# Pair routing moved into the operand stage, and an output bias added in eight pieces

### What is the reference?

```python
xn = _layernorm(x, axis=-1)
x = x + _L3_attn_ref(xn, ...) + _L3_ffn_ref(xn, ...)
...
gate_logits = jnp.einsum('bsd,ed->bse', x, gate_w)              # 8 experts
topw, sel = jax.lax.top_k(gate_logits, 2)
topw = jax.nn.softmax(topw.astype(jnp.float32), axis=1)         # over the positions, for each of the two ranks
for e in range(8):
    c = jnp.sum(jnp.where(sf == e, wf, 0.0), axis=1)
    lo_up   = 2.0 * (xt @ up_A[e].T @ up_B[e].T)
    lo_gate = 2.0 * (xt @ gate_A[e].T @ gate_B[e].T)
    ch = c[:, None] * silu(base_up + lo_up) * (base_gate + lo_gate)
    ...
```

### Which lines change?

The routing of pairs becomes a class of five methods, called from inside the operand stage: the router's matmuls before the projection of tile 2, the vector work in five parts behind the tiles 2 to 6 and a sixth part behind the last tile, the exponential at step 4, the two reductions on GpSimd behind its tiles 3 and 4, and the transposes and copies behind the last two tiles. The memory of the routing is laid behind the operand stage's scratch. The bias is added tile by tile on GpSimd behind each of the first eight units.

```diff
-    with stage(nc, *names, *(Routing.SEMAPHORES if routed is not None else ()), pool=True) as \
+    router = None if routed is None else PairRouting if w_router.shape[2] == E3 else Routing
+    with stage(nc, *names, *(router.SEMAPHORES if routed is not None else ()), pool=True) as \
-        routing = Routing(m, routed, w_router, route_sems) if routed is not None else None
+        routing = router(m, routed, w_router, route_sems) if routed is not None else None
...
                 last.then_inc(proj, 1)
                 if t >= lag:
                     turn(t - lag)
-            if routing is not None:
+            if isinstance(routing, Routing):
                 pe.wait_ge(taken, 2 * (NT - 1))
                 routing.tensor_ranks(pe, 0)
-            for t in range(NT - lag, NT):
+            if isinstance(routing, PairRouting):
+                pe.wait_ge(taken, 2 * NT)
+            for i, t in enumerate(range(NT - lag, NT)):
                 turn(t)
+                if isinstance(routing, PairRouting):
+                    routing.tensor_spread(pe, i)
...
-                if routing is not None and 2 <= t < 6:
+                if routing is not None and 2 <= t < 1 + routing.PARTS:
-                routing.vector(dve, 4, 0)
+                routing.vector(dve, routing.PARTS - 1, 0)
...
+                if isinstance(routing, PairRouting) and t >= NT:
+                    routing.scalar_keep(act, t - NT)
-                if t == 2 and routing is not None:
+                if routing is not None and t == routing.EXP_AT:
...
                 pool.tensor_tensor(qs4[:, :, 2, :], qk3[:, 0:NM, :], qs4[:, :, 0, :], ALU.subtract).then_inc(stacked, 1)
                 pool.tensor_tensor(ks4[:, :, 1, :], qk3[:, NM:2 * NM, :], ks4[:, :, 0, :],
                                    ALU.subtract).then_inc(stacked, 1)
+                if isinstance(routing, PairRouting) and t in (3, 4):
+                    routing.pool_reduce(pool, t - 3)
...
+class PairRouting:
+    SEMAPHORES = ("logits", "route_steps", "shifted", "maxes", "maxes_all", "lowered_maxes", "exped", "sums", "sums_all",
+                  "spread", "spread_turned", "spread_kept")
+    PARTS, EXP_AT = 6, 4
+    def __init__(self, m, f, w_router, sems):
+        self.m, self.f, self.w_router = m, f, w_router
+        (self.logits, self.steps, self.shifted, self.maxes, self.maxes_all, self.lowered, self.exped, self.sums,
+         self.sums_all, self.spread, self.turned, self.kept) = sems
+    def tensor_logits(self, pe):
+        m = self.m
+        for t in range(NT):
+            for k in range(KD):
+                last = pe.matmul(m.ps[:, 1, D + t * E3:D + (t + 1) * E3], m.xn_t[:, k, t * P:(t + 1) * P],
+                                 self.w_router[:, k, :], start=(k == 0), stop=(k == KD - 1))
+        last.then_inc(self.logits, 1)
+    def tensor_spread(self, pe, r):
+        m, f = self.m, self.f
+        for kind, src in enumerate((f.ohx, f.wx)):
+            for c in range(NC):
+                n = 4 * r + 2 * kind + c
+                pe.wait_ge(self.spread, TC * (n + 1))
+                if n >= 4:
+                    pe.wait_ge(self.kept, n - 3)
+                for j in range(TC):
+                    last = pe.transpose(m.ps[:, n % 4, j * P:(j + 1) * P], src[:, r, c * TC + j, :], m.ident[:, :])
+                last.then_inc(self.turned, 1)
+    def scalar(self, act):
+        tw = self.f.tw[:, :, :]
+        act.wait_ge(self.lowered, 1)
+        act.activation(tw, tw, ACT.Exp).then_inc(self.exped, 1)
+    def scalar_keep(self, act, r):
+        m, f = self.m, self.f
+        for kind, dst in enumerate((f.oh, f.wb)):
+            for c in range(NC):
+                n = 4 * r + 2 * kind + c
+                act.wait_ge(self.turned, n + 1)
+                act.activation(dst[:, r, c * CH:(c + 1) * CH], m.ps[:, n % 4, :], ACT.Copy).then_inc(self.kept, 1)
+    def pool_reduce(self, pool, i):
+        f = self.f
+        ready, done, op = ((self.maxes, self.maxes_all, RMAX), (self.sums, self.sums_all, RADD))[i]
+        pool.wait_ge(ready, 1)
+        pool.partition_all_reduce(f.red_all[:, 2 * i:2 * i + 2], f.red[:, 2 * i:2 * i + 2], P, op).then_inc(done, 1)
+    def vector(self, dve, part, bank=None):
+        m, f = self.m, self.f
+        tw = f.tw[:, :, :]
+        if part == 0:
+            self.step = Steps(dve, self.steps)
+            dve.wait_ge(self.logits, 1)
+            dve.tensor_copy(f.lg[:, :, :], m.ps[:, 1, D:D + NT * E3].rearrange("p (t e) -> p t e", e=E3)
+                            ).then_inc(self.shifted, 1)
+            dve.wait_ge(self.shifted, 1)
+            for t in range(NT):
+                dve.max(f.top[:, t, :], f.lg[:, t, :]).then_inc(self.steps, 1)
+            self.step.count += NT
+        step = self.step
+        if part == 1:
+            dve.wait_ge(self.steps, step.count)
+            dve.tensor_reduce(f.red[:, 0:2], f.top[:, :, 0:2].rearrange("p t r -> p r t"), AX.X,
+                              ALU.max).then_inc(self.maxes, 1)
+            for t in range(NT):
+                dve.max_index(f.idx[:, t, :], f.top[:, t, :], f.lg[:, t, :]).then_inc(self.steps, 1)
+            step.count += NT
+        if part == 2:
+            dve.wait_ge(self.steps, step.count)
+            step(dve.tensor_copy(f.idxf[:, :, :], f.idx[:, :, :]))
+            dve.wait_ge(self.maxes_all, 1)
+            dve.tensor_tensor(tw, f.top[:, :, 0:2], f.red_all[:, 0:2].unsqueeze(1).broadcast_to([P, NT, 2]),
+                              ALU.subtract).then_inc(self.lowered, 1)
+        if part == 3:
+            dve.wait_ge(self.exped, 1)
+            dve.tensor_reduce(f.red[:, 2:4], tw.rearrange("p t r -> p r t"), AX.X, ALU.add).then_inc(self.sums, 1)
+        if part == 4:
+            dve.wait_ge(self.sums_all, 1)
+            step(dve.reciprocal(f.red[:, 0:2], f.red_all[:, 2:4]))
+            step(dve.tensor_tensor(tw, tw, f.red[:, 0:2].unsqueeze(1).broadcast_to([P, NT, 2]), ALU.mult))
+        if part == 5:
+            for r in range(2):
+                for t in range(NT):
+                    dve.tensor_scalar(f.ohx[:, r, t, :], m.iota_x[:, :], f.idxf[:, t, r:r + 1], 2.0,
+                                      ALU.is_equal, ALU.mult).then_inc(self.spread, 1)
+                for t in range(NT):
+                    dve.tensor_copy(f.wx[:, r, t, :], f.tw[:, t, r:r + 1].broadcast_to([P, P])).then_inc(self.spread, 1)
...
-                if q == 0:
-                    dve.wait_ge(biased, 1)
+                    dve.wait_ge(biased, t + 1)
...
-            pool.tensor_tensor(m.acc[:, :, :], m.acc[:, :, :], out_bias[:, :].unsqueeze(1).broadcast_to([P, NT, D]),
-                               ALU.add).then_inc(biased, 1)
...
+                if n < NT:
+                    pool.tensor_tensor(m.acc[:, n, :], m.acc[:, n, :], out_bias[:, :], ALU.add).then_inc(biased, 1)
...
-            ar = Arena(arena, a.free)
+            ar = Arena(arena, a.scratch_end)
...
+            ar = Arena(arena, a.free)
+            assert ar.at <= a.scratch_end
-                attention_operands(nc, m, a, wqkv, bqkv, 1, False, NM, HD, (early_in, early_done), into[3], b)
-                route_pairs(nc, m, f, w.route)
+                attention_operands(nc, m, a, wqkv, bqkv, 1, False, NM, HD, (early_in, early_done), into[3], b,
+                                   None, f, w.route)
```

More of the change, by code:

```diff
@@ L1171 @@
     SEMAPHORES = ("logits", "route_steps", "shifted", "exped", "chosen", "ranked")
-    PARTS = 5
+    PARTS, EXP_AT = 5, 2
     def __init__(self, m, f, w_router, sems):
@@ L2105, in _ @@
                     pool.tensor_tensor(f.acc[:, c, :], f.acc[:, c, :], f.sq[:, i % 2, :], ALU.add).then_inc(square_summed, 1)
[L2110 to L2116, removed]
-        tw = f.tw[:, :, :]
-        by_slot = tw.rearrange("p t r -> p r t")
-        @block.tensor
-        def _(pe):
-            for t in range(NT):
[L2123 to L2160, removed]
@@ L2161, in _ @@
             for t in range(NT):
-                dve.max(f.top[:, t, :], f.lg[:, t, :]).then_inc(steps, 1)
+                dve.max_index(f.idx[:, t, :], f.top[:, t, :], f.lg[:, t, :]).then_inc(self.steps, 1)
             step.count += NT
[L2164 to L2168, removed]
@@ L2169, in _ @@
-            step.count += NT
-            dve.wait_ge(steps, step.count)
+        if part == 2:
+            dve.wait_ge(self.steps, step.count)
             step(dve.tensor_copy(f.idxf[:, :, :], f.idx[:, :, :]))
-            dve.wait_ge(maxes_all, 1)
+            dve.wait_ge(self.maxes_all, 1)
             dve.tensor_tensor(tw, f.top[:, :, 0:2], f.red_all[:, 0:2].unsqueeze(1).broadcast_to([P, NT, 2]),
-                              ALU.subtract).then_inc(shifted, 1)
-            dve.wait_ge(exped, 1)
@@ L2176, in _ @@
-            dve.tensor_reduce(f.red[:, 2:4], by_slot, AX.X, ALU.add).then_inc(sums, 1)
-            dve.wait_ge(sums_all, 1)
+                              ALU.subtract).then_inc(self.lowered, 1)
```

(5 more changed lines are left out.)

### Where does the old version spend its time?

The page is one execution under the profiler, slowest core; times in us unless marked ns, Lnnn a source line. Parts: engine busy times, 40 slices in busy tenths (PEclk is TensorE's granted clock), DMA queues, the critical chain, the costliest instruction groups (busy, mean ns, idle before and its releaser), DMA issues. The chain is left out here.

```text
span 4531.1 us, 61109 instructions
## 1 busy us (share of the span) xinstructions
PE 3633.1 (80%) x22456; PEld 2153.0 (48%) x22456; DVE 2598.5 (57%) x5390; ACT 1817.5 (40%) x2679; POOL 726.6 (16%) x866
## 2 busy tenths in 40 slices
PE   6887868787578688887856887796987988898897
PEld 3434244342435436353344565564744653663572
DVE  6757667575654545545456355455754665664664
ACT  2362634627263443635413343442045126116206
POOL 3101121111100100001002232231311311220230
PEclk8998989989789899898877898997998999899899
DMA  5404224041400000000010000002000000000000
GB/s 185 131 30 131 61 80 132 29 145 47 150 1 1 29 1 29 1 5 24 1 63 19 28 5 23 28 5 72 1 1 29 1 1 29 1 1 29 1 1 10
DMA packets 147108, 177.23 MB, mean 39 GB/s; under 512 B 16385, under 2 KB 123393, under 8 KB 146689
## 3 DMA queue, kind: packets, MB, share of 16 engines
q1 hardware_dynamic: 138320, 153.03, 10.8%
q0 software_dynamic: 6144, 16.79, 1.1%
q10 hardware_dynamic: 2320, 3.28, 0.2%
HBM read 126.40 MB, written 51.38 MB: 39 GB/s over the span
## 5 line engine op out<-in xcount | busy, mean ns | idle before, releaser
L679 DVE TENSOR_REDUCE arena<-ps 128x2 f32<-128x1024 f32 (+3 forms) x768 | 697.1, 951 | 118.7 <-PE ps L647 113.9
L877 ACT ACTIVATE arena<-ps 128x1024 f32<-128x1024 f32 (+3 forms) x768 | 574.8, 812 | 104.7 <-PE ps L784 100.4
L960 DVE TENSOR_TENSOR arena<-arena,tri 128x256 f32<-128x256 f32 x512 | 209.5, 422 | 295.2 <-ACT arena L877 290.4
L447 PE MATMUL ps<-arena,xn_t 128*128 128x512 f32 (+1 forms) x768 | 296.0, 538 | 102.0 <-issue 69.5
L784 PE MATMUL ps<-arena 64*128 64x512 f16 (+3 forms) x1536 | 257.8, 349 | 119.8 <-ACT arena L877 78.9
L801 PE MATMUL ps<-arena 128*17 128x512 f32 (+3 forms) x3072 | 339.1, 515 | 6.4 <-DVE arena L960 4.1
L877 ACT ACTIVATE attention<-ps 128x1024 f32<-128x1024 f32 (+3 forms) x384 | 287.9, 809 | 134.1 <-PE ps L784 134.0
L2307 ACT ACTIVATE arena<-ps 128x256 f32<-128x256 f32 x192 | 63.6, 381 | 637.9 <-PE ps L2249 598.2
L784 PEld LDWEIGHTS ps<-arena 64*128 64x128 f16 x1536 | 71.0, 94 | 467.2 <-ACT arena L877 379.2
L801 PE MATMUL ps<-attention 128*33 128x512 f32 (+3 forms) x1536 | 291.5, 503 | 0.0
L647 PE MATMUL ps<-arena 64*128 64x512 f16 (+3 forms) x1536 | 236.6, 334 | 30.6 <-DVE arena L679 29.7
(11 more groups left out here) (311 smaller groups left out, 6675.0 us busy)
## 6 DMA issues: line engine op xcount, KB each, us to landing
arena<-w_experts SPq DMA_DIRECT2D x128, 256.0 KB, 3.4
acc<-sums SPq DMA_DIRECT2D x16, 1024.0 KB, 5.8
x_next<-sums SPq DMA_DIRECT2D x16, 1024.0 KB, 9.0
arena<-slots_x SPq DMA_DIRECT2D x32, 512.0 KB, 4.5
slots_y<-arena SPq DMA_DIRECT2D x32, 512.0 KB, 4.4
sums<-acc SPq DMA_DIRECT2D x24, 512.0 KB, 2.9
making<-basis SPq DMA_DIRECT2D x16, 768.0 KB, 5.5
slots_x<-arena SPq DMA_DIRECT2D x1, 4096.0 KB, 28.5
```

The costliest lines, as they stand in the source:

```text
L447: last = pe.matmul(m.ps[:, 2 * (t % 2) + j, 0:w], m.xn_t[:, k, t * P:(t + 1) * P], wqkv[:, k, c0:c0 + w], start=(k == 0), stop=(k == KD - 1))
L679: dve.reduce_max(a.mp[:, 2 * j:2 * j + 2, qt, c], out[:, :, 0:w], AX.X).then_inc(self.pair_out, 1)
L877: act.activation(a.p[:, v % ring, :, q0:CH], m.ps[:, b:b + 2, q0:CH], ACT.Exp, scale=HD ** -0.5).then_inc(exped, 1)
L960: dve.tensor_tensor(diag, diag, keep, ALU.min).then_inc(masked, 1)
```

### What were the times without the change?

| what | value |
|---|---|
| time, median of 3 | 4524.48 us (4520.27 to 4527.63) |
| time of the profiled execution | 4532.83 us |
| its span | 4531.1 us |
| mean granted TensorE clock | 0.897 |
| TensorE matmul busy | 3633.1 us (80%) |
| VectorE busy | 2598.5 us (57%) |
| ScalarE busy | 1817.5 us (40%) |
| GpSimd busy | 726.6 us (16%) |

### What happened to the run time?

The edit hardly moved the run time (+0.25%).

| kernel | median, us | ratio to before, 95% interval | profiled span, us |
|---|---|---|---|
| before | 4526.29 (12 runs) | | 4531.1 |
| after | 4538.28 (12 runs) | 1.0025 [1.0016, 1.0034] | 4536.2 |

The change makes the kernel 12.0 us slower, 3.0 us a batch. The two spans differ by 5 us only, because everything ahead of the last layer happened to take 7.3 us less in the profiled execution after (its first memset starts at 3083.85 us instead of 3091.17). From that memset to the end the last layer takes 1452.3 us instead of 1439.9.

What follows compares the result with a forecast made beforehand. GpSimd's configuration switches in the last layer's operand stage were to set the pace: 28.6 us added less 22.8 removed is 5.8 us a batch, 23 us in all, giving 4547 us, 8 times in 10 between 4490 and 4575 us.

Steps and rivals of the forecast that it cites:

- the sign: Whole kernel: slower, as GpSimd's in-line switches outweigh the removed stage; chance of slower by over 0.2% 0.62.
- The switches: Operand stage, end of tile 3 to end of tile 7: four GpSimd switches of 7.1 us, 20.3 us more a batch.
- The strongest case for the other side: GpSimd's switch towards the reductions takes only 1 us: net minus 6.4 us a batch, 4499 us.
- The removed stage: Last layer, pair routing before the experts' first matmul: its removal as a stage gives about 18.9 us a batch.
- VectorE starved by the router's matmuls: Operand stage, before tile 2: the router's matmuls starve VectorE for 3.3 us, as in the first layer.
- The tail: Tail: eight copies of 0.6 us join it; with the 3.3 us starvation of VectorE, about 5 us a batch.
- the forecast of 5.8 us a batch: Last layer, net loss: 28.6 us added less 22.8 removed a batch, 23 us in all.
- The bias: Experts' units: eight bias pieces no longer hold up VectorE's subtraction (4.58 us against 0.69), 3.9 us gained.
- The other side: Whole kernel: near 4435 us if no switch is paid, held unlikely; chance of faster by over 0.2% 0.24.

### Why was the prediction right, and where it was off?

The forecast was 4547 us, slower, and the time is 4538.28 us, slower. The reason given for the sign is the measured cause. **The main cause: GpSimd loads another configuration before a reduction over the partitions (5.9 us) and again before ordinary work (7.2 us), and putting two reductions between its tiles puts four such switches a batch in line.** With both reductions replaced by ordinary additions (which leaves the maximum and the sum over the partitions out), and all else of the change in place, the kernel takes 4463.63 us, 60.7 us less than the kernel before on the same chip. With the switches the change costs 12.0 us. So 72.7 us hang on them.

Point by point, per batch:

- The switches. Forecast: in the operand stage GpSimd needs 35.8 us from the end of tile 3 to the end of tile 7, 20.3 more than before. Measured: 36.0, 35.2, 36.1 and 37.1 us, mean 36.1, 20.9 more than the 15.2 before. The size was right by some luck: the switch to the reductions is 5.9 us, not 7.1, and a wait of 2.7 to 3.7 us for ScalarE ahead of tile 7 had not been counted. The strongest case for the other side, a switch to the reductions of only 1 us and 4499 us, falls with the 5.9.
- The removed stage. Forecast 18.9 us; from ScalarE's last store to the experts' first product it was 20.7 us and is 1.9, a gain of 18.8.
- VectorE starved by the router's matmuls. Forecast 3.3 us, and the wait is 3.33 us; but VectorE catches up a little, and the first four tiles end 2.8 us later relative to the first.
- The tail. This is the mis-sized term. Forecast about 5 us for eight copies; measured 2.2 us (6.06 us from GpSimd's last tile to ScalarE's last instruction, 3.86 before). The first four copies run while TensorE turns the last tile, where ScalarE used to wait; and a copy among others costs 0.5 us, not 0.6. These 2.8 us are, in number, the whole difference between the forecast of 5.8 us a batch and the measured 3.0.
- The bias. Forecast 3.9 us gained by the eight pieces, measured 4.3 us in the experts stage. The size was right by luck, and the step was wrong. The forecast took it that in the kernel before nobody waits for the switches. But the one back delays the addition by 7 us, onto VectorE's work. With the routing moved and the bias left in one addition the kernel takes 4538.40 us, just as long as with the pieces: there is no switch ahead of the addition any more. Taken alone from the kernel before, the pieces gain 20.7 us (4505.12 us), and taking away the switches alone gains the same (4504.14 us): two ways to one gain, and the change had both. The luck: the pieces alone make the experts stage 6.3 us shorter, for with VectorE's delay a wait of TensorE and a stretch at its lower clock in the middle of that stage go too. In the changed kernel some 2 us of this are lost again: its experts start at a lower clock.
- The other side. The forecast said near 4435 us if no switch is paid. That is too low by 29 us, since it took the switches off in full, 28.4 us a batch. Measured, 26.2 us of switches a batch cost 18.2: without them GpSimd waits for VectorE and ScalarE again. In the same way, with both reductions behind tile 4 the batch has one pair of switches less, 13.1 us, and got back 5.8 us ahead of the experts (4515.89 us in all).

One small thing stays open. From the row stores to the next batch the changed kernel takes 0.5 us more, and with the bias pieces alone it is 1.2 us more than before. The four batches before differ by 1.4 us in this stretch, and no run isolates it.

### What carries over to other kernels?

A GpSimd instruction that needs another configuration costs its switch, about 6 us there and 7 us back here, and not its 0.4 us. Where it stands alone in a stage that others fill, the switch there can be hidden, but the one back may be paid in the next stage, as 20 us were here. Between ordinary GpSimd work both stand in line, and each alternation pays again. So count alternations before moving such an instruction into a pipeline, and look at when the first ordinary GpSimd instruction behind it starts, for a delayed one may collide with VectorE. When two parts of a change remove the same wait, time each alone: here their gains did not add.

### What did the runs show of the hardware?

- Both directions of the switch cost, and are charged to nobody: the pause is named issue, 5.8 to 6.1 us towards the reduction and 6.8 to 7.8 us back, in all 16 cases. The Trainium skill, page GPSIMD Engine Reference, section 2.1 Instruction dispatch, says that the first call to freshly loaded GpSimd code pays a load of about 6 us that no instruction in the profile shows. The runs agree for the way there; the way back is longer, 7.2 us in the mean.
- A long GpSimd addition with operands in SBUF holds back only some of VectorE's work. In the kernel before, next to the addition of 4.50 to 4.99 us, the subtraction with two SBUF operands took 3.57 to 4.67 us. In the run with the routing moved and the bias in one addition the operations with one operand from the accumulator (L2349, L2350) took 0.69 us beside such an addition. The Trainium skill, page GPSIMD Engine Reference, section 1. Specifications, says that GpSimd shares SBUF interfaces with VectorE instructions that have two SBUF inputs; the trace agrees. The eight short pieces never meet such a subtraction. VectorE's operations beside them all read the accumulator, and take no longer than elsewhere (407 to 415 ns against 397 to 423 for 128x256). So the runs don't show what a short piece does to a subtraction with two SBUF operands.
- The length of the experts stage goes with TensorE's clock at its start. In the 16 batches of the four kernels that have the bias pieces the time to the row stores follows the granted clock of the first 10 us without exception: 49.0 us at 1.00, 50.5 to 50.7 at 0.83 to 0.85, 50.8 at 0.79 and 0.80, 51.1 at 0.75 and 51.6 at 0.70. That the clock makes this difference is argued from that order, and no run isolates it.
- What brings the clock down there stays open. It was 0.84, 0.83, 0.70 and 0.75 in the four batches after, behind operand stages in which TensorE had waited twice for some 10 us. But without the switches, where these waits are gone, it was still 0.75 and three times 0.83. In all of these batches TensorE pauses for 3.7 to 4.9 us right before the experts, against 1.9 before the change. And with that 1.9 it was 1.00, 0.83, 0.83 and 1.00 in the kernel before and 1.00 in all four batches with the bias pieces alone. The last batch after, and the last batch without switches:

```profile
4243.99:4253.99 10.00, 10.00 (x19) 4.54 (x20) 5.81 (x10) 1.24 (x1) 0.00 (x0) 0.75 0.01 2
...
4171.35:4181.35 10.00, 10.00 (x22) 4.66 (x22) 6.14 (x11) 1.24 (x1) 0.00 (x0) 0.83 0.01 2
```

The columns of these rows are the stretch, its length, the busy time of TensorE, its weight loads, VectorE, ScalarE and GpSimd with their counts, the granted clock as a share of 2.4 GHz, the DMA share and GB/s. The granted clock has two levels, 1.2 and 2.4 GHz, and the share is their mean over the stretch. The 16 low-rank products took 9.62 us in the last batch after and 7.10 before.
